# Attention rows in alternating order, and the causal mask added by VectorE

**Profiler page.** One profiled execution on the slowest core, in us unless ns is written; L12 is line 12 of the kernel. 1 busy time (PEld: TensorE's weight loads), 2 busy tenths in 40 slices (PEclk: granted clock), 3 DMA queues, 4 the chain that ended last, 5 costly groups with the idle time before them and its releaser, 6 DMA issues. The chain is left out here.

```text
span 2724.0 us, 42399 instructions
## 1 busy us (share of the span) xinstructions
PE 2506.3 (92%) x13753; PEld 1983.7 (73%) x13769; DVE 1685.8 (62%) x2765; ACT 1264.5 (46%) x2395; POOL 897.9 (33%) x1042
## 2 busy tenths in 40 slices
PE   8999999979899898898889988999989999999797
PEld 6888888857677676676667766888867878787543
DVE  4333333357777777777777776744435655655698
ACT  3111111138888787777878872201023232321298
POOL 1222222225555455555455551211101101010297
PEclk9999999989999999999999998999988999999899
DMA  5333335333333333433333235434321222212255
GB/s 189 124 124 124 123 123 170 109 98 93 88 92 88 87 90 89 100 86 93 90 87 88 71 86 187 180 129 162 123 93 47 88 75 82 81 62 78 101 217 208
DMA packets 218603, 301.16 MB, mean 111 GB/s; under 512 B 78624, under 2 KB 134176, under 8 KB 218400
## 3 DMA queue, kind: packets, MB, share of 16 engines
q1 hardware_dynamic: 218400, 298.63, 35.3%
HBM read 164.37 MB, written 117.44 MB: 103 GB/s over the span
## 5 line engine op out<-in xcount | busy, mean ns | idle before, releaser
L908 POOL TENSOR_SCALAR prob<-prob,factor 128x640 f32<-128x640 f32 (+7 forms) x512 | 376.6, 746 | 516.5 <-DVE factor L874 516.5
L878 DVE TENSOR_TENSOR pT_lo<-ps_t,pT_hi 128x512 fp32r<-128x512 f32 x576 | 397.3, 690 | 172.8 <-ACT pT_hi L846 163.6
L767 PE MATMUL ps_s<-kT,qT 128*128 128x512 f32 (+2 forms) x1536 | 395.5, 366 | 86.1 <-ACT prob L840 84.9
L869 DVE TENSOR_REDUCE neg_max<-ps_s 128x1 f32<-128x640 f32 (+7 forms) x512 | 384.4, 751 | 78.1 <-PE ps_s L769 60.4
L767 PEld LDWEIGHTS ps_s<-kT,qT 128*128 128x128 f32 x1536 | 272.3, 191 | 184.9 <-ACT prob L840 130.3
L846 ACT ACTIVATE pT_hi<-ps_t 128x512 fp32r<-128x512 f32 x576 | 344.0, 597 | 134.2 <-PE ps_t L796 127.8
L840 ACT ACTIVATE prob<-ps_s,neg_max 128x640 f32<-128x640 f32 (+7 forms) x512 | 379.4, 744 | 20.1 <-DVE neg_max L869 19.3
L796 PE MATMUL ps_t<-ident_r,prob_words 128*128 128x128 f32 x2304 | 290.0, 249 | 13.9 <-issue 13.8
L809 PE MATMUL ps_o<-pT_hi,v_sb 128*128 128x512 f32 x576 | 271.5, 471 | 11.7 <-ACT y_both L851 9.4
L796 PEld LDWEIGHTS ps_t<-ident_r,prob_words 128*128 128x128 f32 x2304 | 236.9, 141 | 31.0 <-issue 14.5
L373 ACT ACTIVATE split<-rot 128x1536 fp32r<-128x1536 f32 x32 | 47.6, 1489 | 442.9 <-POOL rot L466 442.9
(11 more groups left out here) (170 smaller groups left out, 4409.7 us busy)
## 6 DMA issues: line engine op xcount, KB each, us to landing
qkv<-split SPq DMA_DIRECT2D x32, 1536.0 KB, 6.3
q_sb<-qkv SPq DMA_DIRECT2D x128, 256.0 KB, 2.7
x_in<-x SPq DMA_DIRECT2D x64, 512.0 KB, 3.3
x_in<-in_x SPq DMA_DIRECT2D x32, 512.0 KB, 6.9
k_sb<-qkv SPq DMA_DIRECT2D x64, 256.0 KB, 4.6
y_low<-y_both SPq DMA_DIRECT2D x128, 128.0 KB, 2.3
yT<-y_sb SPq DMA_DIRECT2D x128, 128.0 KB, 2.6
x_res<-in_x SPq DMA_DIRECT2D x32, 512.0 KB, 3.4
```

What stands on the lines that cost most here:

```text
L767: nc.tensor.matmul(out[:, first:first + wide], qT[:, v % Q_RING, h, :], kT[:, gi, part, first:first + wide], start=(part == 0), stop=(part ...
L869: nc.vector.tensor_reduce(neg_max[:, n:n + 1], ps_s[n % S_RING][:, 0:width(n)], axis=AX.X, op=ALU.max, negate=True).then_inc(max_ready, 1)
L878: nc.vector.tensor_tensor(pT_lo[:, k % PT, :], ps_t[plan.bank("transpose", k)][:], pT_hi[:, k % PT, :].bitcast(F32), ALU.subtract).then_in ...
L908: nc.gpsimd.tensor_scalar(row, row, factor[:, n:n + 1], 1.0, ALU.mult, ALU.mult).then_inc(p_normed, 1)
```

**Timings so far.**

| what | value |
|---|---|
| median of three runs | 2724.52 us (2723.76 to 2727.03) |
| the profiled execution, and its span | 2725.81 us, 2724.0 us |
| PE, DVE, ACT busy over the span | 2506.3 us (92%), 1685.8 us (62%), 1264.5 us (46%) |
| mask matmuls, 700 to 1500 us | 389, 90.0 us busy |
| mean granted TensorE clock | 0.974 of full speed |

**Reference program.**

```python
qg = q.reshape(b, t, HKV, GROUP, DH)
att = jnp.einsum('bthgd,bshd->bhgts', qg, k) / np.float32(np.sqrt(DH))
causal = jnp.tril(jnp.ones((t, t), dtype=bool))
att = jnp.where(causal[None, None, None, :, :], att, -jnp.inf)
att = jax.nn.softmax(att, axis=-1)
y = jnp.einsum('bhgts,bshd->bthgd', att, v).reshape(b, t, d)
return y @ Wo
```

**Change tried.** Units come in pairs of a long and a short tile, (7, 0), (6, 1), (5, 2), (4, 3). Before, the four rows of a unit came one after the other; now a row of the long unit and a row of the short one alternate. Long rows have two buffers of two banks, short rows one buffer of one bank, and the transposes have two banks in place of three. The matmul of the identity with the mask is gone; VectorE adds the mask to the last 128 columns of the scores in PSUM ahead of the maximum.

```diff
-    RINGS = 3
+    RINGS = 2
...
+        self.rows = [(2 * w + s, h) for w in range(self.UNITS // 2) for h in range(GROUP) for s in range(2)]
+        self.last_row = [max(n for n, (u, _) in enumerate(self.rows) if u == v) for v in range(self.UNITS)]
...
-        row_at = [starts[n // GROUP] + n % GROUP * row_cost(self.units[n // GROUP][1]) * share for n in range(self.ROWS)]
+        row_at, at = [], 0.0
+        for v, _ in self.rows:
+            row_at.append(at)
+            at += row_cost(self.units[v][1]) * share
+        starts = [row_at[v // 2 * 2 * GROUP] for v in range(self.UNITS)]
...
-        first = max(starts[v + 1] + self.SETTLE - self.first_job[v] * step for v in range(self.UNITS))
+        first = max(row_at[self.last_row[v]] + self.SETTLE - self.first_job[v] * step for v in range(self.UNITS))
...
-        ps_s = [bank(f"ps_s{i}", 2) for i in range(S_RING)]
+        ps_long = [bank(f"ps_s{i}", 2) for i in range(2)]
+        ps_short = bank("ps_s2")
...
+        def scores_of(n):
+            return ps_long[n // 2 % 2] if n % 2 == 0 else ps_short
...
-                it.wait(pe, exp_done, ROWS, n - S_RING)
-                out = ps_s[n % S_RING]
+                it.wait(pe, exp_done, ROWS, n - (4 if n % 2 == 0 else 2))
+                out = scores_of(n)
...
-                        nc.tensor.matmul(out[:, first:first + wide], qT[:, v % Q_RING, h, :], kT[:, gi, part, first:first + wide],
-                                         start=(part == 0), stop=(part == 1 and m < banks - 1))
-                nc.tensor.matmul(out[:, width(n) - P:width(n)], K.ident_h[:], K.mask[:], start=False, stop=True)\
-                    .then_inc(s_done, 1)
+                        last = nc.tensor.matmul(out[:, first:first + wide], qT[:, v % Q_RING, h, :],
+                                                kT[:, gi, part, first:first + wide], start=(part == 0), stop=(part == 1))
+                last.then_inc(s_done, 1)
...
             def maximum(it, n):
                 it.wait(dve, s_done, ROWS, n)
-                nc.vector.tensor_reduce(neg_max[:, n:n + 1], ps_s[n % S_RING][:, 0:width(n)], axis=AX.X, op=ALU.max,
+                diagonal = scores_of(n)[:, width(n) - P:width(n)]
+                nc.vector.tensor_tensor(diagonal, diagonal, K.mask[:], ALU.add).then_inc(masked, 1)
+                it.wait(dve, masked, ROWS, n)
+                nc.vector.tensor_reduce(neg_max[:, n:n + 1], scores_of(n)[:, 0:width(n)], axis=AX.X, op=ALU.max,
                                         negate=True).then_inc(max_ready, 1)
```

More of the change, by code:

```diff
@@ L606, in attention @@
         NG = B * HKV // GROUPS
-        S_RING, Q_RING, PT, Y_RING = 2, 4, 8, 4
+        Q_RING, PT, Y_RING = 4, 8, 4
         PROBS = JOBS // GROUPS
@@ L635, in attention @@
         s_done = sem("s_done")
+        masked = sem("masked")
         max_ready = sem("max_ready")
@@ L649, in width @@
         def width(n):
-            return (plan.units[n // GROUP][1] + 1) * P
+            return (plan.units[plan.rows[n][0]][1] + 1) * P
+        def scores_of(n):
+            return ps_long[n // 2 % 2] if n % 2 == 0 else ps_short
         def probabilities(of, n):
-            v, h = n // GROUP, n % GROUP
+            v, h = plan.rows[n]
             slot = plan.first_job[v] % PROBS
@@ L792, in transpose_p @@
                 if j == 0:
-                    it.wait(pe, p_normed, ROWS, GROUP * v + GROUP - 1)
+                    it.wait(pe, p_normed, ROWS, plan.last_row[v])
                 wait_bank(it, "transpose", k)
@@ L830, in copy_queries @@
                 it.wait(act, q_transposed, UNITS, v)
-                it.wait(act, s_done, ROWS, GROUP * (v - Q_RING + 1) - 1)
+                it.wait(act, s_done, ROWS, plan.last_row[v - Q_RING] - (ROWS if v < Q_RING else 0))
                 nc.scalar.activation(qT[:, v % Q_RING].rearrange("p h k -> p (h k)"), ps_t[plan.bank("queries", v)][:], ACT.Copy)\
@@ L835, in exponential @@
             def exponential(it, n):
-                v = n // GROUP
+                v, h = plan.rows[n]
                 it.wait(act, max_ready, ROWS, n)
-                if n % GROUP == 0:
+                if h == 0:
                     it.wait(act, p_transposed, JOBS, plan.last_job[v] - JOBS // GROUPS)
-                nc.scalar.activation(probabilities(prob, n), tiles(ps_s[n % S_RING][:, 0:width(n)], n), ACT.Exp,
+                nc.scalar.activation(probabilities(prob, n), tiles(scores_of(n)[:, 0:width(n)], n), ACT.Exp,
                                      bias=neg_max[:, n:n + 1], accum_out=row_sum[:, n:n + 1]).then_inc(exp_done, 1)
```

**After the run.** New time over old: 1.0641, so slower.

The changed kernel took 2900.11 us (median of four runs, 2896.57 to 2906.04) against 2725.78 for the kernel before: a ratio of 1.0641, 95% interval 1.0620 to 1.0663. It is 174 us slower; the prediction had 2736 us.

The account below looks back on a forecast made before the run. VectorE was to bound the attention stage: its need of 1.89 us a row, held near 92% busy, gives 2.07 us a row, about 1% more over the stage's 1050 us. Forecast 2736 us, range 2682 to 2785.

Parts of the forecast that it names:

- That VectorE becomes the bound, so that its load sets the time: Attention stage: VectorE's need rises from 1.56 to 1.89 us a row, above TensorE and ScalarE, so its idling decides the time.
- That two transpose banks hold VectorE near 92%, 1% in all: Attention transposes: losing one of three PSUM banks, with queueing, holds VectorE near 92%, 2.07 us a row, about 1% more.
- The sum itself: Attention stage: VectorE's 1.89 us a row at near 92% gives 2.07 us a row, about 1% more over 1050 us.
- The 0.05 us for VectorE's wait for its own addition: VectorE in attention: between adding the mask and taking the maximum it waits for its own result, estimated at 0.05 us.
- That TensorE gains 0.10 to 0.15 us a row from the lost mask matmul: TensorE in attention: removing the mask matmul saves an estimated 0.10 to 0.15 us of its time a row.
- That alternation removes most of the wait for exponentials: TensorE's score loads: alternation with two long buffers and a short one removes most of the 102 us wait for exponentials.
- The other side: Attention stage: rings give enough room, VectorE runs at 96%, 1.98 us a row, kernel ends at 2685 us; faster overall 0.42.

**Why the prediction was wrong.**

The main cause of the slowdown is that the new row order makes the probabilities late for the jobs that transpose them, because the jobs were not moved back. A long tile's last row now shares its reciprocal with the short row after it, and the start of the jobs is counted from the start of that last row, no longer from its end. Each takes off 9.1 units of the plan's time (about 3 us at the changed kernel's pace). A long tile's first transpose so stands 2.9 plan units, about 1 us, behind that reciprocal, where it stood 21.1 before, and GpSimd's scaling of a 1024-column row takes about 1.1 us by itself. TensorE therefore stops once for each long tile, 1.5 us each, 62.5 us in the 800 from 700 to 1500 us. Moving all jobs back by 12.6 plan units, with nothing else changed, took that wait away and brought the kernel from 2900.1 to 2779.0 us, 121 of the 174 us lost. Moving them forward by 18.9 in the kernel before, with its old order, three transpose banks and mask on TensorE, made the same wait and cost 336 us.

Point by point:

- **That VectorE becomes the bound, so that its load sets the time,** was the step that failed. Its work was sized well: the addition was put at 280 ns and took 290, and its need at 1.89 us a row, where it was busy for 1.82 (606 us over 333 rows). But it idled for 24% of the time, as before, since it waited for work that came late. The prediction compared the loads of the engines and did not ask when a row's result is due in the plan, though the lines that count the jobs' start were in the diff; its sum had nothing for late probabilities, and getting rid of them gave back 121 of the 174 us.
- **That two transpose banks hold VectorE near 92%, 1% in all** was mis-sized. That a bank is held until VectorE's subtraction was named rightly, but two banks alone in the kernel before cost 82 us, 3.0%, with TensorE's weight loads for the transposes waiting 61 us of 800 for that subtraction. The Trainium skill, page "Trainium Kernel Development and Optimization", section "Best Practices", says that consistent bubbles can mean that SBUF or PSUM ran out. This run agrees, with 97 short stops of the probability transposes in 800 us that the kernel with three banks does not have.
- **The sum itself** was loose. 1.89 us at 92% is 2.05 us a row, no more than before; the 2.07 of the prediction is 91%, and 1% on the stage would be 2.08. The 0.05 us for VectorE's wait for its own addition stood on no row; the maxima of the changed kernel show about 0.03 (1.4 us of idle time before 42 of them).
- **That TensorE gains 0.10 to 0.15 us a row from the lost mask matmul** brought no gain. With the mask alone moved to VectorE, TensorE was busy for 1.75 us a row in place of 1.83, and the kernel took 13 us more; putting it back on TensorE made the changed kernel 26 us faster. Less than a tenth of a microsecond on TensorE was exchanged for 0.29 on an engine that lies in every row's chain.
- **That alternation removes most of the wait for exponentials** held, if barely: 102 us over 389 rows became 41 over 333, about half of it for each row. It was worth less than what the same order brought with it.
- **The other side**, VectorE at 96% and 2685 us, supposed that the rings give room enough. No run was faster than the kernel before.

How the 53 us that are left with the jobs moved back divide stays open. In the trace of that run two waits of TensorE's matmuls stand out. For a transpose bank that VectorE has not yet freed they wait 61 us of 800, against 3 in the kernel before; this fits the missing third bank, which alone made 46 us of it in the old order. For ScalarE's copy of the one output bank they wait 40 us, against 6. That second wait is 5 us with two banks alone, 20 with the mask alone on VectorE, and 49 in the changed kernel with the mask back on TensorE, so it comes in the main with the new row order; no run took it away. Against both stands the shorter wait for exponentials, 29 us of the matmuls in place of 64.

**What to carry to other kernels.**

In a kernel whose engines each follow a fixed order, as here, a change of the order of one kind of work can move the due time of everything behind it: work out for each hand-over how far the consumer stands behind its last producer, before and after, and move the consumers along. A shared step (here one reciprocal for two rows) makes its first user wait for its last one. And an engine's idle time is not by itself room for work: with VectorE 24% idle, an additional 0.29 us a row still cost 13 to 26 us.

**What the runs showed of the hardware.**

TensorE's granted clock was lower in the runs with late probabilities. In four stretches of 200 us from 700 us on it is 0.98 to 1.00 in the kernel before, 0.94 to 0.97 in the changed kernel, 0.96 to 0.99 in the changed kernel with its jobs moved back by 12.6 plan units, and 0.82 to 0.85 in the kernel before with its jobs moved forward by 18.9, where each row kept TensorE busy for 2.18 us in place of 1.83. Not every wait does this: the kernel before with two transpose banks, whose matmuls waited 79 times for a bank, 0.9 us at the longest, kept 0.98 to 1.00. The order of time of the changed kernel shows how it goes. The rows of PE are the low half of the same 512-column multiplication, and once the high half; the two of ACT are what the stop waited for:

```profile
1030.38 0.39 PE L815 MATMUL ps_o<-pT_lo,v_sb 128*128 128x512 f32 x1
...
1031.57 1.11 ACT L846 ACTIVATE prob<-ps_s,neg_max 128x1024 f32<-128x1024 f32 x1 [0.70 <-DVE neg_max L878]
...
1032.67 0.59 ACT L857 ACTIVATE y_both<-ps_o 128x512 f32<-128x512 f32 x1
...
1033.32 0.50 PE L815 MATMUL ps_o<-pT_hi,v_sb 128*128 128x512 f32 x1 [2.01 <-ACT y_both L857]
...
1035.91 0.63 PE L815 MATMUL ps_o<-pT_lo,v_sb 128*128 128x512 f32 x1
...
1040.96 0.40 PE L815 MATMUL ps_o<-pT_lo,v_sb 128*128 128x512 f32 x1
```

```profile
1024.00:1031.00 7.00, 5.68 (x35) 4.55 (x34) 5.49 (x11) 5.17 (x11) 1.72 (x3) 1.00 0.09 19
1034.00:1038.00 4.00, 4.00 (x19) 3.31 (x18) 2.67 (x5) 2.23 (x6) 1.57 (x3) 0.60 0.33 66
1040.00:1046.00 6.00, 5.25 (x32) 4.06 (x32) 4.66 (x9) 5.18 (x13) 1.75 (x3) 1.00 0.48 131
```

The second fence is the busy time of the engines before, in and behind the slow stretch, the clock third from the end of each line. TensorE stood for 2.01 us for ScalarE's copy of the output bank, which has its place in ScalarE's fixed order behind the exponential of a 1024-column row. Ahead of that stop the clock was at its upper level, 2.4 GHz; soon after it TensorE ran mostly at the lower, 1.2 GHz (0.60 in the mean), and the same matmul took 0.63 us in place of 0.39. It was busy for all of these 4 us, and by 1040.96 the matmul is back at 0.40. So this stop was paid a second time in slower matmuls behind it. The Trainium skill, page "TensorE: Matmul & The Clock Gate", section "A second HAM failure mode: psum-queue depth-cycling", tells of a kernel whose matmul engine idled briefly and often between groups of matmuls and so went to and fro between the two rates. This trace agrees, with 0.39 and 0.63 us, though the wait here was for another engine's result.
